# Thirty-six unrolled identity turns in place of forty-four in loops, ahead of the first tile of an RWKV layer

## What was changed

The loops go. `warm_up` takes a number of single turns, all to the first 128 columns of one of two banks. The four groups, with the waits for two, four and five statistics between them, had 24, 4, 8 and 8 turns; now they have 20, 6, 6 and 4.

```diff
             def warm_up(times):
-                with pe.Fori(0, times):
-                    for m in range(M):
-                        for k in range(SUB // 2):
-                            nc.tensor.transpose(ps[:, T_PAIR[0] + m, k * P:(k + 1) * P], ident[:, :], ident[:, :])
+                for i in range(times):
+                    nc.tensor.transpose(ps[:, T_PAIR[0] + i % M, 0:P], ident[:, :], ident[:, :])
...
+            warm_up(20)
+            pe.wait_ge(s_mv, 2)
             warm_up(6)
-            pe.wait_ge(s_mv, 2)
-            warm_up(1)
             pe.wait_ge(s_mv, 4)
-            warm_up(2)
+            warm_up(6)
             pe.wait_ge(s_mv, 5)
-            warm_up(2)
+            warm_up(4)
             turn_own()
             turn_edges()
             layer1(0, 0)
```

## The computation

```python
xn = layernorm(x)                       # (1, 4096, 256)
xx = shift(xn, one token)
k, v, r = ((xn * mix + xx * (1 - mix)) @ W.T for mix, W in ...)
s = (sigmoid(r) * wkv(time_decay, time_first, k, v)) @ Wo.T   # scan over all tokens
gf = global_net(mean(xn))
out = xn
for _ in range(3):
    out = out + coupling(gf, coupling_net(out)) * twist(out)
x = x + s * silu(out)
```

## Baseline

| what | value |
|---|---|
| time, median of 3 runs | 108.5 us (108.47 to 108.52) |
| profiled execution | 108.61 us, span of its slowest core 106.7 us |
| busy share | PE 93%, DVE 85%, ACT 76%, POOL 45% |
| chain that ended last | PE 67%, DVE 16%, issue 12%, of it PE L1192 7% |
| one identity turn at L1192, core 2 | 272 / 418 / 445 ns, min / median / max |
| PEclk, in tenths over 40 slices | 9 in all of them |

### One profiled run, no edit

How to read it: one execution, slowest core, us unless ns; L and a number is a source line. 1 busy time by engine, 2 the same in 40 slices (tenths; PEclk the granted TensorE clock), 3 DMA queues, 4 the chain that set the end, 5 groups by cost and what they waited for, 6 DMA issues and landing times.

```text
span 106.7 us, 1481 instructions; the slowest of 8 cores (105.8 to 106.7 us)
## 1 busy us (share of the span) xinstructions
PE 99.3 (93%) x357; PEld 53.8 (50%) x357; DVE 90.8 (85%) x231; ACT 81.1 (76%) x144; POOL 47.7 (45%) x66
## 2 busy tenths in 40 slices
PE   3999899999999999999999999999999999999900
PEld 3999466555556545564534444434444444456600
DVE  0480998999989999998863999998999999999781
ACT  3130957498998999989934999989999999977220
POOL 3249007499699149963080017017290099000510
PEclk9999999999999999999999999999999999999999
DMA  1889998994000000000000000000000000005013
GB/s 4 271 215 308 293 301 179 310 324 139 5 0 0 0 3 0 0 0 0 3 6 0 0 0 0 0 0 0 0 0 0 0 0 0 0 6 193 6 54 143
DMA packets 6792, 7.37 MB, mean 69 GB/s; under 512 B 816, under 2 KB 5632, under 8 KB 6784
## 3 DMA queue, kind: packets, MB, share of 16 engines
q1 hardware_dynamic: 6608, 7.24, 22.1%
q10 hardware_dynamic: 176, 0.04, 0.4%
HBM read 6.76 MB, written 0.52 MB: 68 GB/s over the span
## 4 chain that ended last, share of the span: by engine, by line
PE 67%; DVE 16%; issue 12%; ACT 2%; POOL 1%; DVEq 0%; POOLq 0%; ACTq 0%
PE ps L1231 41%; PE ps L1192 7%; PE ps L1225 6%; DVE weight L1006 4%; PE ps L1264 3%; PE ps L1278 3%; DVE prev_v L1019 2%; PE ps L1198 2%; DVE h L1052 1%; DVE turned L364 1%; PE ps L1291 1%; PE ps L1284 1%; DVE prev_v L1047 1%; DVE prev_v L1036 1%; DVE prev_v L1031 1%
## 5 line engine op out<-in xcount | busy, mean ns | idle before, releaser
L1231 PE MATMUL ps<-mixed,w_kvr 128*128 128x512 f32 x72 | 33.0, 594 | 0.0
L1231 PE MATMUL ps<-x_all,w_kvr 128*128 128x512 f32 x64 | 28.7, 595 | 0.0
L1231 PEld LDWEIGHTS ps<-x_all,w_kvr 128*128 128x128 f32 x64 | 11.9, 190 | 14.6 <-issue 14.0
L1231 PEld LDWEIGHTS ps<-mixed,w_kvr 128*128 128x128 f32 x72 | 12.7, 190 | 11.5 <-issue 11.5
L825 DVE BATCH_NORM_STATS2 stats<-x_all 128x6 f32<-128x256 f32 x32 | 11.8, 411 | 4.2 <-DMA x_all<-x 4.2
L498 POOL TENSOR_SCALAR xn_stage<-x_all,neg_mean,rstd 128x256 f32<-128x256 f32 x24 | 13.0, 554 | 2.5 <-issue 1.1
L586 ACT ACTIVATE weight<-ps,one_minus 128x512 f32<-128x512 f32 x14 | 9.5, 687 | 1.7 <-PE ps L1225 1.7
L894 DVE SCALAR_TENSOR_TENSOR mixed<-ps,vecs,weight 128x512 f32<-128x512 f32 x14 | 10.3, 746 | 0.3 <-ACT weight L586 0.3
L369 POOL TENSOR_TENSOR state<-state,turned 128x512 f32<-128x512 f32 x3 | 5.2, 1746 | 11.7 <-DVE turned L364 11.7
L659 ACT ACTIVATE weight<-weight,neg_o 128x512 f32<-128x512 f32 x14 | 10.0, 716 | 0.1
L591 ACT ACTIVATE prev_v<-ps,one_minus 128x512 f32<-128x512 f32 x14 | 9.5, 686 | 0.5 <-PE ps L1225 0.5
(11 more groups left out here) (146 smaller groups left out, 171.5 us busy)
## 6 DMA issues: line engine op xcount, KB each, us to landing
x_all<-x SPq DMA_DIRECT2D x7, 512.0 KB, 11.8
x_all<-x SPq DMA_DIRECT2D x2, 256.0 KB, 3.6
x_all<-x_own_t SPq DMA_DIRECT2D x1, 512.0 KB, 4.0
w_c<-cn_w SPq DMA_DIRECT2D x1, 256.0 KB, 5.0
w_kvr<-wk_t SPq DMA_DIRECT2D x1, 256.0 KB, 7.9
w_kvr<-wv_t SPq DMA_DIRECT2D x1, 256.0 KB, 9.0
r_tanh<-distance_in SPq DMA_DIRECT2D x1, 256.0 KB, 9.0
w_kvr<-wr_t SPq DMA_DIRECT2D x1, 256.0 KB, 5.9
```

The source lines that it names most:

```text
L1231: last = mm(ps[:, pair + m, :], w[:, k, m * P:(m + 1) * P], src[:, k, :], start=(k == 0), stop=(k == M - 1))
```

## A guess before measuring

TensorE's unneeded identity turns were taken to set the pace at the start. Eight fewer save 0.87 us, but core 3's late input caps the gain near 0.7 us: 108.5 - 0.7 = 107.8 us, range 107.4 to 108.3.

## Timing with the edit

Run time went down by 0.61%.

The changed kernel ran at 0.9939 times the time of the kernel before (95% interval 0.9922 to 0.9955): 107.72, 107.89 and 107.94 us against a median of 108.53 us. In a second batch it took 107.65 us (107.63 to 108.0) against 108.5 us, ratio 0.9928 (0.9903 to 0.9953). So the change is worth 0.6 to 0.85 us. That execution took 107.64 us, the span of its slowest core is 105.9 us.

The account below looks back on a forecast made before the run.

Parts of the forecast that it names:

- The identity turns were on the path, and their input was not: Core 2's start: 44 identity turns run to 9.68 us, input there since about 7.9 us, so some 1.6 us on the path.
- Eight fast turns, 0.87 us: Core 2's TensorE: speed-up moment stays, so eight turns of 109 ns go, 0.87 us; own turns start near 8.65 us.
- The start carries through to the end: Start to end: core 4 began own turns 0.96 us before core 2, span 0.9 us shorter, so an earlier start reaches the end.
- The late own tile caps the gain near 0.7 us: Core 3's start: statistics late, at 8.15 us; input caps the gain near 0.7 us, making it the slowest core, 107.8 us.
- None of the waits stops core 2: Waits between core 2's identity turn groups: none should stop it, as all statistics are there at 6.6 us, during its first 26 turns.
- The rival, a clock that comes up too late: TensorE's clock up only behind the first real products: 3.6 us of work takes twice as long, about 111.3 us; slower 0.07.

## Looking back

### Why the prediction was right

**Main cause.** The gain comes from eight identity turns fewer in front of the own tile's turns; nothing else in the change has an effect that shows. With the count alone cut to 36 in the old loops of four the kernel took 107.70 us (ratio 0.993), as the changed kernel does (107.65 us, 0.9928); with the turns unrolled but the count put back to 44 it took 108.45 us (ratio 0.9999, 0.9982 to 1.0017). The identity turns had kept TensorE busy up to 9.7 us in core 2, one of the two slowest, although its own tile had been normalised since 7.9 us. Only loops of two, a form that neither kernel has, cost time of their own: 36 turns in them took 108.25 us.

**The identity turns were on the path, and their input was not: right.** Before, all eight cores did their eight own turns in 1.04 us without a wait between them. In the changed kernel seven of eight cores needed 1.19 to 1.32 us, paced by the normalised blocks. The slack was there and is now mostly used.

**Eight fast turns, 0.87 us: right in size, but the moment of the speed-up is not fixed.** The forecast took the moment at which the turns speed up as fixed, so that the turns saved are ones of 109 ns. The start of the own turns foreseen for core 2, 8.65 us, was 8.14 us in one execution and 7.60 us in another: that moment differs by core and by execution. In one execution of the kernel with 44 unrolled turns they took from 6.55 us in one core to 7.91 us in another. Over all cores, the latest start of the own turns went from 9.53 to 8.38 us, 1.15 us: 0.87 us for the turns, 0.07 us for the earlier start of TensorE's list, and some 0.2 us for an earlier speed-up. In the slowest core the wait for input took 0.28 us back (its own turns took 1.32 us in place of 1.04 us), and the latest first product moved by 0.99 us, from 11.22 to 10.23 us. That the sum comes out so near at the slowest core is in part luck.

**The start carries through to the end: right.** From the first product to the end a core takes 95.4 to 95.7 us in nearly every core and kernel whose first products ran at the faster level, whatever its start. There are two exceptions. One core lost 0.75 us, in which VectorE waited 1.19 us for x tile 4; one of the kernel with 28 turns lost 0.4 us, with a wait of 0.92 us for the same tile. Both had begun early (9.45 and 9.19 us) and neither set the time of its execution; other cores that began at 8.79 and 9.16 us lost nothing.

**The late own tile caps the gain near 0.7 us: right in kind.** The gain was 0.6 to 0.85 us. The forecast named core 3, whose own tile had come late in the one profile it had. Which core is late changes with the execution. In the changed kernel it was core 6, with its statistics of the second half begun at 6.08 us, and the chain that ended last in it starts with that load. Where the load came at 7.04 us, in one execution of the 36 turns in loops of four, the time was 108.52 us, that of the kernel before. The cap is a spread over executions and not one core's.

**None of the waits stops core 2: right there, not everywhere.** Its 36 turns ran without a gap between products. In the changed kernel core 5 stood 0.39 us at the first wait for statistics and core 6 0.16 us at the second. Neither pause cost TensorE its faster level.

**The rival, a clock that comes up too late: not at 36 turns, but real.** The forecast gave slower 0.07, with a time near 111.3 us if own turns, first product and light turns (3.6 us) took twice as long. With 28 turns the kernel was faster still (107.1 to 107.5 us). With 20 turns and nothing behind them seven of eight cores ran their first products at the slower level, 3.4 to 3.75 us for four in place of 1.96 us, and the kernel took 110.2 us (109.9 to 110.6); it is less than 111.3 us, among other things because the own turns took 1.29 to 1.94 us and not in every core twice their 1.04 us. In five of the seven the granted clock fell to 0.50 between 8 and just over 10 us, after TensorE had stood idle for 1.86 to 2.25 us and while it did its own turns or right behind them; in the other two the turns had not speeded up before the pause, and own turns and first products ran at the slower level. The Trainium skill, TensorE: Matmul & The Clock Gate, section on the HAM clock gate, says that the slow clock is the default and that activity lifts it; the trace with 20 turns agrees: the one core that idled only 0.41 us had its first products at the faster level.

### What to carry to other kernels

Work that only keeps an engine awake has a length, and it is right when its end meets the arrival of the first real input in the slowest core: compare the two starts in every core, not only in the slowest one. Here the first eight turns, 0.87 us, gave 0.6 to 0.85 us at the end; the next eight, with the input coming last in most cores, gave 0.2 us at the median. Below that it turned over abruptly: from 28 to 20 turns the kernel went from about 107.5 to 110.2 us, so keep some turns too many rather than too few, and measure the step below as well.

### What was not expected of the hardware

- A hardware loop was free or dear by its body: at TensorE's faster level, with four turns in a pass, 109 ns for a turn, as unrolled; with two in a pass, 180 ns, or 0.14 us more for a pass.
- TensorE's faster level can be lost some time after a pause, not in it: with 20 turns the eight own turns of core 4 still took 1.30 us behind 1.86 us of idle time, and the four products after them 3.75 us at a granted clock of 0.50. In the kernel with 36 turns in loops of four core 3 idled for 1.71 us, did 8 identity turns and its own, and its first four products took 1.96 us; whether it was the shorter pause or the turns behind it that saved the clock was not tried.
- The row of the granted clock reads 1.00 over the first microseconds, while the turns there are 0.22 us apart and later ones 0.11 us: in core 0 of the kernel with 20 turns those took 4.53 us, and its first four products 3.42 us, all at a granted clock of 1.00. At the start of a kernel the level is read from the spacing of equal instructions, not from that row.
- The second half of the own tile, 256 KB, was there by 4.67 us in core 5 of the kernel before and at 6.66 us in core 3 of the same execution, and at 7.04 us in a core of its form with 36 turns; one late core of eight decides an execution's time once the identity turns no longer hide it.
